# A graph kernel's node rows in edge order: an indirect gather replaced by 783 one-hot products in steps, and two stores of the self stage in another order

## What was changed

The destinations' gather and its stores are gone. `dst` is sorted, so the edges in tiles of 128 and the nodes in tiles of 128 are two sorted lists, and 783 steps along both (8 passes of 98) meet each pair that shares a node. In each step ScalarE's queue loads a tile of `xp` rows and the 128 destination ids, spread over all partitions; VectorE compares them with the node ids (a one-hot matrix); TensorE multiplies; VectorE adds the product to the sum kept for the tile of edges; and ScalarE stores the sum to `dst_x`. ScalarE reads the tile numbers of each step from DRAM into registers. The lists are made at the end of pass 0. The zero fill of `aggr_src` moves from after pass 0 into it. In the self stage SyncE stores `x1` of round r-1 ahead of its wait for the gathers of round r, instead of `x1` of round r-2 behind that wait.

```diff
@@ SyncE @@
+            sp.dma_start(table_part[0:1, 0:tails], A["dst"][0:tails * P].rearrange("(o i n) -> o i n", n=P, o=1)[:, :, P - 1]).then_inc(tails_loaded, 16)
-            for g in range(GROUPS):
-                sp.wait_ge(dst_got[g % 2], 16 * U * (g // 2 + 1))
-                sp.dma_start(dstx_g[:, g * U:(g + 1) * U, :], got[g % 2][:, :, :]).then_inc(dst_stored[g % 2], 16)
...
                 if isinstance(s, int) and s == 1:
+                    sp.wait_ge(steps_made, 4)
...
+                    sp.dma_start(step_edge[:, :], step_edges[0:STEPS].partition_broadcast(P)).then_inc(steps_loaded, 16)
+                    sp.dma_start(step_node[:, :], step_nodes[0:STEPS].partition_broadcast(P)).then_inc(steps_loaded, 16)
...
+            sp.wait_ge(step_stored, 16 * (STEPS + 2))
...
+                y = r - 1
+                if live(y, NROUNDS):
+                    sp.wait_ge(ln_step, LN * (ROUNDS + y + 1))
+                    sp.dma_start(x1_g[:, nodes(y), :], e_x[1 - b]).then_inc(x1_stored[1 - b], 16)
+                if live(r, NROUNDS):
                     sp.wait_ge(e_gathered[b], 8 * NS * Q * (r - b + 2))
                     sp.dma_start(nsum_g[:, nodes(r), :], e_got[b][:, :, D:2 * D]).then_inc(sums_kept[b], 16)
-                y = r - 2
-                if live(y, NROUNDS):
-                    sp.wait_ge(ln_step, LN * (ROUNDS + y + 1))
-                    sp.dma_start(x1_g[:, nodes(y), :], e_x[b]).then_inc(x1_stored[b], 16)
@@ GpSimd @@
-            pool.wait_ge(first_ready, 3)
-            for g in range(GROUPS):
-                b = g % 2
-                if g >= 2:
-                    pool.wait_ge(dst_stored[b], 16 * (g // 2))
-                for t in range(U):
-                    pool.indirect_dma_start(got[b][:, t, :], None, A["x"][:, :],
-                                            OFF(ap=dst_row_t[:, g * U + t:g * U + t + 1], axis=0)).then_inc(dst_got[b], 16)
+            pool.wait_ge(first_ready, 1)
@@ ScalarE, after pass 0 @@
+            def load_step(k, h):
+                edge, node = step_at_edge(k), step_at_node(k)
+                act.wait_ge(step_mm, k + 1)
+                act.sem_inc(passed_by, 1)
+                act.dma_start(step_x[h], xp[ds(node, P), :]).then_inc(step_loaded[h], 16)
+                act.dma_start(step_dst[h][:, :], dst_vals[ds(edge, P)].partition_broadcast(P)).then_inc(step_loaded[h], 16)
+            def store_step(k, h):
+                edge = step_at_edge(k)
+                act.wait_ge(step_added, k + 3)
+                act.wait_ge(step_stored, 16 * (k + 2))
+                act.sem_inc(passed_by, 1)
+                act.dma_start(dst_x[ds(edge, P), :], step_sum[h][:, :]).then_inc(step_stored, 16)
...
+            with act.Fori(2, (STEPS - STEPS_9) // 2) as i:
+                for h in range(2):
+                    load_step(2 * i + h, h)
+                    store_step(2 * i + h - 3, 1 - h)
@@ VectorE @@
+            def step_columns(k, h):
+                dve.wait_ge(step_loaded[h], 16 * (k - h + 2))
+                dve.wait_ge(step_mm, k + 1)
+                V.tensor_scalar(step_hot[h], step_dst[h][:, :], step_node[:, ds(k, 1)], None, ALU.is_equal).then_inc(hot_ready, 1)
+            def step_sums(k, h):
+                dve.wait_ge(step_mm, k + 3)
+                dve.wait_ge(step_added, k + 2)
+                dve.wait_ge(step_stored, 16 * (k + 1))
+                V.scalar_tensor_tensor(step_sum[h][:, :], step_sum[1 - h][:, :], step_keep[:, ds(k, 1)], ps_step[h],
+                                       ALU.mult, ALU.add).then_inc(step_added, 1)
...
                     V.tensor_tensor(rows_c, rows_c, xw[:, at, :], ALU.add).then_inc(scaled, 1)
+                    if stepping:
+                        step_columns(k, h)
                     dve.wait_ge(scaled, done + 2)
                     scan_chunk(s, i, b, c, rows_c, beside)
+                    if stepping:
+                        step_sums(k, h)
@@ TensorE @@
+            def step_product(k, h):
+                pe.wait_ge(hot_ready, k + 1)
+                pe.wait_ge(step_added, k + 1)
+                M(ps_step[h], step_hot[h], step_x[h], start=True, stop=True).then_inc(step_mm, 1)
```

More of the change, by code:

```diff
@@ L41 @@
 X_PARTS = 20
+STEP_COLS = 7
+STEPS = 8 * CHUNKS * GROUPS
+LAST_TILE = NP // P - 1
+assert 2 * LAST_TILE + 1 <= STEPS - 1 and STEPS <= 2 * T and STEPS <= STEP_COLS * P
 EPS_MLP = 1e-6
@@ L72, in build_program @@
     src_vals = dram("src_vals", [NP])
+    dst_vals = dram("dst_vals", [NP])
+    step_edges, step_nodes = dram("step_edges", [STEP_COLS * P]), dram("step_nodes", [STEP_COLS * P])
+    step_at = [dram(f"step_at{h}", [1, STEP_COLS * P], i32) for h in range(2)]
     in_rows = dram("in_rows", [NP], i32)
@@ L109, in build_program @@
         dst_f = sb("dst_f", [P, T + 1])
-        weight = sb("weight", [P, T])
+        step_keep = sb("step_keep", [P, 2 * T])
+        weight, weight01 = step_keep[:, 0:T], step_keep[:, T:2 * T]
         weight9 = sb("weight9", [P, T])
         weight90 = sb("weight90", [P, T])
-        weight01 = sb("weight01", [P, T])
         same = sb("same", [P, T])
@@ L116, in build_program @@
         end9 = sb("end9", [P, T])
-        dst_hi = sb("dst_hi", [P, T])
-        dst_lo = sb("dst_lo", [P, T])
+        step_node = sb("step_node", [P, 2 * T])
+        dst_hi, dst_lo = step_node[:, 0:T], step_node[:, T:2 * T]
         src_hi = sb("src_hi", [P, T])
@@ L121, in build_program @@
         whole = sb("whole", [P, T], i32)
-        off = sb("off", [P, T])
+        step_edge = sb("step_edge", [P, 2 * T])
+        off, scratch = step_edge[:, 0:T], step_edge[:, T:2 * T]
         first_row_t = sb("first_row_t", [P, T], i32)
-        dst_row_t = sb("dst_row_t", [P, T], i32)
+        first_rows = first_row_t[:, :].bitcast(fp32)
+        step_hot = [first_rows[:, h * P:(h + 1) * P] for h in range(2)]
+        step_x = [first_rows[:, 2 * P + h * D:2 * P + (h + 1) * D] for h in range(2)]
+        step_dst = [sb(f"step_dst{h}", [P, P]) for h in range(2)]
+        step_sum = [sb(f"step_sum{h}", [P, D]) for h in range(2)]
+        step_i, step_j, step_k = (sb(n, [P, STEP_COLS]) for n in ("step_i", "step_j", "step_k"))
+        step_ij = [sb(f"step_ij{h}", [P, STEP_COLS], i32) for h in range(2)]
         first_of_t = sb("first_of_t", [P, T], i32)
@@ L150, in build_program @@
         before_all = sb("before_all", [P, T])
-        scratch = sb("scratch", [P, T])
         add_row_t = sb("add_row_t", [P, T], i32)
@@ L236, in build_program @@
         ps_eq, ps_sum = ps[6], ps[7]
+        ps_step = [ps[1][:, 0:D], ps[2][:, 0:D]]
         names = """const_pads const_zeros const_all prep first_ready src_loaded in_loaded weights_loaded copied
@@ L245, in build_program @@
             passed_by prep_ps table_step graph_step weights_step scaled ln_step ln_act f_row f_norm
-            e_step zeroed x_copied""".split()
+            e_step zeroed x_copied tails_loaded steps_made steps_kept steps_loaded hot_ready step_mm step_added step_stored""".split()
         (const_pads, const_zeros, const_all, prep, first_ready, src_loaded, in_loaded, weights_loaded,
@@ L254, in build_program @@
          f_sq, f_sd, src_slot_ready, out_freed, passed_by, prep_ps, table_step, graph_step, weights_step,
-         scaled, ln_step, ln_act, f_row, f_norm, e_step, zeroed, x_copied) = [sem(n) for n in names]
-        (idx_loaded, x1_stored, m_idx, m_rows, m_ea, m_val_loaded, m_got, tot_stored, dst_got, dst_stored, src_stored,
+         scaled, ln_step, ln_act, f_row, f_norm, e_step, zeroed, x_copied, tails_loaded,
+         steps_made, steps_kept, steps_loaded, hot_ready, step_mm, step_added, step_stored) = [sem(n) for n in names]
+        (idx_loaded, x1_stored, m_idx, m_rows, m_ea, m_val_loaded, m_got, tot_stored, step_loaded, src_stored,
          m_add_loaded, msum_stored, self_stored, sums_kept, e_idx_loaded, e_loaded, e_x1_loaded, e_gathered, out_stored,
@@ L259, in build_program @@
             [sem(f"{n}{b}") for b in range(2)] for n in
-            ("idx_loaded x1_stored m_idx m_rows m_ea m_val_loaded m_got tot_stored dst_got dst_stored src_stored "
+            ("idx_loaded x1_stored m_idx m_rows m_ea m_val_loaded m_got tot_stored step_loaded src_stored "
              "m_add_loaded msum_stored self_stored sums_kept e_idx_loaded e_loaded e_x1_loaded e_gathered out_stored "
@@ L371, in _ @@
                          A["dst"][FULL * T:FULL * T + 1].rearrange("(p t) -> p t", p=1)).then_inc(in_loaded, 16)
+            sp.wait_ge(const_pads, 4)
+            tails = N // P
+            sp.dma_start(table_part[0:1, 0:tails], A["dst"][0:tails * P].rearrange("(o i n) -> o i n", n=P, o=1)[:, :, P - 1]).then_inc(tails_loaded, 16)
             sp.wait_ge(first_ready, 2)
@@ L376, in _ @@
             sp.dma_start(line(src_vals), src_f[:, :]).then_inc(copied, 16)
+            sp.dma_start(line(dst_vals), dst_f[:, 0:T]).then_inc(steps_kept, 16)
             sp.wait_ge(const_zeros, 1)
@@ L443, in one_step @@
```

(103 more changed lines are left out.)

## The computation

```python
def _layernorm(x, axis=-1, eps=1e-05): ...
# N_NODES = 50000, 50000 edges, D_FEAT = 64, K = 10, ALPHA = 0.1; dst is sorted, src is not
def step(h, _):
    msgs = h[edge_src] * edge_weight[:, None]
    agg = segment_sum(msgs, edge_dst, num_segments=N_NODES)
    return (1.0 - ALPHA) * agg + ALPHA * x, None
h, _ = scan(step, x, None, length=K)
x = _layernorm(x + h)
# then messages along all edges, both ways
s, r = concat(src, dst), concat(dst, src)
h_nodes = mlp(x, self_layers)                       # 64 -> 128 -> 64, layernorms
messages = mlp(concat(x[s], e), msg_layers)         # 96 -> 128 -> 64
aggr = segment_sum(messages, r, num_segments=N_NODES)
out = _layernorm(x + mlp(h_nodes + eps * h_nodes + aggr, node_layers))
```

## Where the time went without the edit

| what | value |
|---|---|
| time, median of 3 | 8779.32 us (8766.82 to 8782.0) |
| the profiled execution | 8765.19 us, its span 8763.4 us |
| GpSimd busy | 5590.1 us, 64% of the span |
| VectorE busy | 4485.3 us, 51% |
| ScalarE busy | 1277.2 us, 15% |
| TensorE matmuls busy | 2735.0 us, 31% |
| VectorE busy between 60 and 300 us | 0.00 us |
| VectorE busy between 560 and 700 us (pass 0 begins) | 138.43 of 140.00 us |
| GpSimd busy between 560 and 700 us | 108.60 of 140.00 us, in 104 instructions |

### Profiler output for the unedited kernel

The page is one execution under the profiler, slowest core; times in us unless marked ns, Lnnn a source line. Parts: engine busy times, 40 slices in busy tenths (PEclk is TensorE's granted clock), DMA queues, the critical chain, the costliest instruction groups (busy, mean ns, idle before and its releaser), DMA issues. The chain is left out here.

```text
span 8763.4 us, 79134 instructions
## 1 busy us (share of the span) xinstructions
PE 2735.0 (31%) x11026; PEld 1994.3 (23%) x11026; DVE 4485.3 (51%) x13287; ACT 1277.2 (15%) x3140; POOL 5590.1 (64%) x5523
## 2 busy tenths in 40 slices
PE   0046531000000000000000012467777763555787
PEld 0011100000000000000000011356666662444676
DVE  0059665333333333333333356666767663555688
ACT  0000000000000000000000012333333331333344
POOL 6777777777777777777777777566666664444000
PEclk9998555555555555555555555565655565555555
DMA  2124335222222222222222222334434332333333
GB/s 87 51 74 140 92 66 115 50 52 51 52 51 52 55 51 53 49 52 51 52 51 52 56 47 56 62 62 63 65 63 63 63 54 57 92 89 92 105 116 100
DMA packets 892214, 592.24 MB, mean 68 GB/s; under 512 B 600564, under 2 KB 752724, under 8 KB 891598
## 3 DMA queue, kind: packets, MB, share of 16 engines
q0 software_dynamic: 221168, 193.42, 15.0%
q1 hardware_dynamic: 612488, 351.89, 13.8%
q10 hardware_dynamic: 58390, 45.38, 1.8%
HBM read 331.21 MB, written 278.15 MB: 70 GB/s over the span
## 5 line engine op out<-in xcount | busy, mean ns | idle before, releaser
L644 POOL DMA_INDIRECT got<-run_sums,idx x3528 | 3351.7, 950 | 1093.8 <-issue 1080.1
L1143 DVE TENSOR_TENSOR got<-got,weight 128x256 f32<-128x256 f32 x882 | 375.2, 425 | 1862.3 <-DMA got<-run_sums,idx 1861.7
L1073 DVE SCALAR_TENSOR_TENSOR sums<-sums,same,got 128x64 f32<-128x64 f32 x3528 | 1008.2, 286 | 528.8 <-DVE got L1145 171.6
L1519 PE MATMUL ps<-sums,carry_sel 128*128 128x64 f32 x20 | 6.9, 447 | 3655.8 <-DVE sums L1073 3655.8
L721 POOL DMA_INDIRECT aggr_src<-xw,m_add x392 | 640.9, 1635 | 505.3 <-DMA aggr_src<-xw,m_add 441.0
L1519 PEld LDWEIGHTS ps<-sums,carry_sel 128*128 128x128 f32 x20 | 5.0, 311 | 3658.9 <-DVE sums L1073 2152.3
L806 ACT ACTIVATE late<-sums,end 128x64 f32<-128x64 f32 x392 | 104.2, 336 | 4896.1 <-DVE sums L1073 4896.1
L741 POOL DMA_INDIRECT xw<-totals,e_idx x392 | 399.4, 1019 | 439.9 <-DVE xw L1364 178.1
L1606 PEld LDWEIGHTS ps<-mean_h,xw 128*128 128x128 f32 x3136 | 608.3, 297 | 146.9 <-issue 146.9
L1606 PE MATMUL ps<-mean_h,xw 128*128 128x1 f32 x3136 | 616.6, 327 | 0.0
L711 POOL DMA_INDIRECT xw<-run_sums,m_src x392 | 408.2, 1041 | 164.0 <-issue 144.6
(11 more groups left out here) (221 smaller groups left out, 6712.1 us busy)
## 6 DMA issues: line engine op xcount, KB each, us to landing
run_sums<-sums SPq DMA_DIRECT2D x882, 128.0 KB, 2.1
got<-run_sums,idx POOLq DMA_INDIRECT x3528, 2.6
totals<-xw SPq DMA_DIRECT2D x196, 128.0 KB, 2.0
dst_x<-got SPq DMA_DIRECT2D x14, 896.0 KB, 3.7
src_x<-got SPq DMA_DIRECT2D x14, 896.0 KB, 3.7
late<-src_hi_rows ACTq DMA_DIRECT2D x28, 448.0 KB, 3.8
aggr_src<-zeros ACTq DMA_DIRECT2D x14, 896.0 KB, 5.9
run_sums<-late SPq DMA_DIRECT2D x98, 128.0 KB, 2.2
```

What stands on the lines that cost most here:

```text
L644: pool.indirect_dma_start(got[b][:, t, :], None, table, OFF(ap=idx[b][:, t:t + 1], axis=0)).then_inc(gathered[b][t // CH], 16)
L1073: V.scalar_tensor_tensor(sums[b][:, t, :], prev, same[:, ds(g * U + t, 1)], rows_s[:, t - c * CH, :], ALU.mult, ALU.add).then_inc(scanned, 1)
L1143: V.tensor_tensor(rows_c, rows_c, bc(step_weight[:, at], D), ALU.mult).then_inc(scaled, 1)
```

## A guess before measuring

GpSimd's indirect DMAs were taken to set the pace from the start to the end of pass 9, with the steps hidden beside them. 8779 - 525 + 35 + 10 - 32 = 8267 us; predicted 8265 us, range 8190 to 8430 us.

## On the chip

The edit cost 26.2% of the run time.

The changed kernel takes 11078.02 us (median of 4 runs, 11072.33 to 11081.37) against 8776.31 us before (median of 4 runs): a ratio of 1.2623, 95% interval 1.2601 to 1.2645. It is slower by 2,302 us. The profiled execution has a span of 11079.6 us, the one before 8763.4 us.

The account below looks back on a forecast made before the run.

Parts of the forecast that it names:

- The gather ahead of pass 0 goes, 520 to 530 us.: Before pass 0: the destinations' 392 gathers, 370.7 us busy and 149.3 us idle, stand alone; removing them saves 520 to 530 us.
- Gathers become dearer beside the steps' work, 35 us, and lists and ends of the passes cost 10 us.: Passes 2 to 9: denser VectorE work makes gathers dearer, 35 us; making lists and longer pass ends add about 10 us.
- The pace: Start to end of pass 9: GpSimd's indirect DMAs set it, a chunk of four gathers taking 5.04 us.
- The steps hide only while a register load stays under about 1.0 us: ScalarE's list, beside the passes' gathers: three register loads a step stay hidden below that; at 1.3 us the gain is gone.
- The way to a slower kernel that the prediction named: ScalarE's list: 1.7 us loads make 7.1 us steps that pace the passes, about 9,840 us; slower by over 0.2%: 0.16.
- The self stage, 32 us.: Self stage: SyncE's index loads no longer queue behind the x1 store, 0.67 us a round, about 32 us over 49 rounds.

## Review

### Why the prediction was wrong

The main cause of the loss is ScalarE's list. In the seven passes 2 to 8 each of the 686 steps reads three tile numbers from DRAM into registers, one after the other. A read takes 1.88 us of instructions and 2.0 to 2.1 us of the list with the pauses between them, and a step came to 8.56 us, while the four gathers that it was to hide beside take 5.04 us. These passes grew from 3518.3 to 5869.1 us. With one read fewer they took 4487.0 us, with none 3551.9 us; all DMAs, sums and waits were kept, though the rows loaded and stored were then not the right ones. The trace of the changed kernel shows the same: between 2000 and 3000 us ScalarE's sequencer has one pause over 0.21 us.

The second cause is the order of the same list in pass 9, where the store of a sum stands behind a wait for the scan, which made scan, scaling, store and landing one serial round, with VectorE's counting between two groups added to it: 1010.6 us in place of 507.5. With the scaling moved one place later the pass took 607.3 us. With both causes taken away the kernel took 8310.77 us beside 8779.63 us before.

- **The gather ahead of pass 0 goes, 520 to 530 us.** Right in kind, 494.0 us in size. GpSimd's list lost the 520.0 us of those gathers, but the gathers of pass 0 took 394.2 + 143.4 = 537.6 us in busy and idle time and not 396.0 + 119.5 = 515.5 us: 18.9 us of the idle time were now waits for VectorE's scan, against 0.3 before, and 7.2 us a wait for the row numbers of the first gather. And 14.5 us, not 11.1, passed until the row that ends the pass was added.
- **Gathers become dearer beside the steps' work, 35 us, and lists and ends of the passes cost 10 us.** The pace held, but the terms were not right. Without the two causes passes 1 to 9 grew by 8.3 + 36.7 + 23.7 = 68.7 us. A gather took 955 ns there against 950, and on one and the same chip 954 ns with the steps and 954 ns without them, so dearer gathers are not shown. GpSimd's idle time before the DMAs that end the passes grew from 78.9 to 121.8 us, 25 us of it in pass 9. VectorE's comparison took 308 ns and its sum 280 ns, 0.59 us for a chunk against the 0.5 us forecast.
- **"The steps hide only while a register load stays under about 1.0 us", and the likeliest case was that it does.** This is the step that failed. No row priced a register load, the forecast put it at nothing in its sum, and it took 1.88 us, 2.0 to 2.1 us with its pauses. The way to a slower kernel that the prediction named is the one that came true; at 1.7 us for a load it gave 7.1 us for a step and 9,840 us in all, and a slower kernel had a chance of only 0.16. What its time lacked is 0.3 to 0.4 us for each load, 0.2 us a step for the loop's branch, and pass 9.
- **Pass 9 was not told apart.** The forecast took its 98 steps like the others. There ScalarE also scales the rows for the store, behind a wait for the scan, and its list tied the steps to the scan, and VectorE counts for about 10 us between two groups: 503.1 us.
- **The self stage, 32 us.** Right in size, 40.1 us in the trace, and 41 us with that part of the change alone. The forecast took one DMA's place in SyncE's list, 0.67 us a round. A round of the stage went from 835.6 / 49 = 17.1 us to 795.5 / 49 = 16.2 us, 0.8 us. The path was only half seen. Before, the load of the indices ended GpSimd's wait for a round 22 times, and 26 times it was VectorE, which itself had waited for the store of `x1` to land (300.1 us in all). After, it was that load 46 times. Both ways became shorter with the new order, and what each gave was not measured apart.

A page of the Trainium skill bears on the failed step: "DMA: Bandwidth & Descriptors", section "Latency and other measured facts", has about 600 ns as the floor of a `tensor_load`. The trace agrees for the load of the number itself in the loop (0.63 us); in pass 9 the same load took 0.45 us, under that floor. A load with a changing index took a second one for the table's address, 1.02 us, and 1.88 us in all. An estimate by that page alone, three times 0.6 us and three DMAs at 0.65 us, would have been 3.75 us for a step, and the steps hidden; the measured 8.56 us decides.

### What to carry to other kernels

A sequencer that reads registers from DRAM is a resource with a rate, and the profile counts it as busy in no column. Price each register load by its instructions and the pauses between them, and compare the whole list for one turn of the loop with the time it is to hide in, before moving work beside a paced loop. When a wait names a DMA, compare the DMA's issue with the end of the wait: here the wait was 5.38 us and ended 1.75 us after the DMA was issued, so the issuing list was late. In an engine's program, work that waits for this turn must not stand ahead of work that another engine needs to end this turn.

### What the runs showed of the hardware that was not expected

- A register load from a DRAM table at a changing index is two loads on ScalarE's sequencer: the address (1.02 us median) and the number (0.63 us), with 0.22 us of register work. At a constant index the address load is missing, and the number took 0.45 us.
- These loads did not overlap each other: they stand one behind the other in the trace, and taking one of three away shortened a step by 2.02 us.
- 784 steps with a comparison of 128x128 on VectorE, three DMAs and a product each, run beside the gathers, did not make GpSimd's indirect DMA dearer: 954 ns with them and 954 ns without on one chip.
